# Graph convolution of a GNN and FFN stack: rows scattered and added in DRAM, replaced by edges sorted on the chip and rows gathered

**Profile.** The page is one execution under the profiler, slowest core; times in us unless marked ns, Lnnn a source line. Parts: engine busy times, 40 slices in busy tenths (PEclk is TensorE's granted clock), DMA queues, the critical chain, the costliest instruction groups (busy, mean ns, idle before and its releaser), DMA issues. The chain is left out here.

```text
span 9041.3 us, 133065 instructions
## 1 busy us (share of the span) xinstructions
PE 5807.4 (64%) x24071; PEld 4153.5 (46%) x24072; DVE 4958.8 (55%) x12526; ACT 3472.5 (38%) x10389; POOL 5762.5 (64%) x4943
## 2 busy tenths in 40 slices
PE   0656656666665665388477777777647777777762
PEld 0444444444444443277255555454435554555542
DVE  6663333333333333413677777777757777777765
ACT  0012222222222221032166666666536666666641
POOL 1048888888888888200277777777537777777750
PEclk9566666666666666699667777777767767677766
DMA  2236666666666666800344444444434444444442
GB/s 71 101 37 69 69 70 70 70 70 69 69 70 70 69 70 69 146 12 0 106 134 135 135 135 137 135 135 134 98 90 134 136 136 134 134 135 134 134 86 59
DMA packets 551854, 874.13 MB, mean 97 GB/s; under 512 B 102088, under 2 KB 420742, under 8 KB 551332
## 3 DMA queue, kind: packets, MB, share of 16 engines
q0 software_dynamic: 421520, 677.37, 41.4%
q1 hardware_dynamic: 129972, 193.68, 6.8%
HBM read 603.66 MB, written 268.59 MB: 96 GB/s over the span
## 5 line engine op out<-in xcount | busy, mean ns | idle before, releaser
L1302 POOL DMA_INDIRECT gat_feat<-feat_table,gat_idx x3232 | 3110.5, 962 | 1788.3 <-issue 1564.2
L549 POOL DMA_INDIRECT acc<-gcn_msg,gcn_idx x1616 | 2554.5, 1581 | 501.3 <-issue 408.8
L1640 PE MATMUL bank<-gat_feat,gat_hot 128*128 128x260 f32 x6464 | 2480.5, 540 | 110.1 <-ACT gat_hot L1332 49.9
L1640 PEld LDWEIGHTS bank<-gat_feat,gat_hot 128*128 128x128 f32 x6464 | 1611.7, 266 | 537.8 <-DVE acc L1522 137.4
L1522 DVE TENSOR_TENSOR acc<-bank,acc 128x260 f32 x3232 | 1359.6, 421 | 653.4 <-PE bank L1640 542.6
L642 PE MATMUL bank<-h,gcn_spread 128*128 x3232 | 1384.2, 603 | 380.5 <-ACT gcn_spread L599 380.5
L642 PEld LDWEIGHTS bank<-h,gcn_spread 128*128 128x128 f32 x3232 | 936.5, 303 | 653.6 <-issue 462.4
L603 ACT COPY gcn_msg<-bank 128x512 f32<-128x512 f32 x808 | 434.3, 589 | 1808.2 <-POOLq L548 1737.1
L588 DVE TENSOR_SCALAR gcn_idx<-gcn_pick,gcn_spare 128x4 int32<-128x4 f32 x404 | 92.4, 229 | 1813.9 <-POOLq L548 1808.9
L1329 ACT ACTIVATE gat_away<-row,minus_rel 128x128 f32<-128x128 f32 x3232 | 1032.2, 390 | 108.9 <-PE bank L1640 54.5
L1352 ACT ACTIVATE gat_feat<-gat_feat 128x64 f32<-128x64 f32 x3232 | 790.0, 332 | 0.0
(11 more groups left out here) (296 smaller groups left out, 6101.7 us busy)
## 6 DMA issues: line engine op xcount, KB each, us to landing
gat_hot_t<-rel_rows SPq DMA_DIRECT2D x202, 512.0 KB
gat_feat<-feat_table,gat_idx POOLq DMA_INDIRECT x3232
acc<-gcn_msg,gcn_idx POOLq DMA_INDIRECT x1616, 3.8
acc<-zero SPq DMA_DIRECT2D x4, 6400.0 KB, 41.3
h<-acc POOLq DMA_DIRECT2D x40, 640.0 KB, 9.7
feat_table<-acc SPq DMA_DIRECT2D x2, 6500.0 KB, 22.5
gat_masks<-mask_rows SPq DMA_DIRECT2D x808, 16.0 KB
x_table<-x SPq DMA_DIRECT2D x1, 6400.0 KB, 20.3
```

The lines of the kernel that those rows point to most:

```text
L549: nc.gpsimd.indirect_dma_start(out=T.acc[k], in_=msg[:, s, k], in_offset=None, compute_op=ALU.add, out_offset=bass.IndirectOffsetOnAxis(ap ...
L1302: nc.gpsimd.indirect_dma_start(out=feat[:, r, w], out_offset=None, in_=T.feat, in_offset=bass.IndirectOffsetOnAxis(ap=idx[:, r * CH + w:r ...
L1640: nc.tensor.matmul(S.bank[k % GROUP][:, 0:ROW], hot[:, s % 2, (k % GROUP) * P:(k % GROUP + 1) * P], feat[:, r, k], start=True, stop=True). ...
```

**Timings so far.**

- time, median of 3 runs: 9051.25 us (9050.22 to 9055.48)
- the profiled execution: 9042.96 us, span 9041.3 us
- POOL busy: 5762.5 us, 64% of the span
- PE busy: 5807.4 us, 64%
- DVE busy: 4958.8 us, 55%
- ACT busy: 3472.5 us, 38%
- indirect DMAs with addition, POOL: 1616
- indirect gathers of the attention layers, POOL: 3232

**Computes.**

```python
edge_index = jnp.stack([src, dst])
x = x + _L0_gnn_ref(_layernorm(x), edge_index, W, b)
# in _L0_gnn_ref:
deg = jnp.zeros((N,)).at[src].add(1.0)
dinv = deg ** (-0.5)                        # self loops are added to the lists
coef = dinv[src_sl] * dinv[dst_sl]
agg = jax.ops.segment_sum(x[dst_sl] * coef[:, None], src_sl, num_segments=N)
return jax.nn.relu(agg @ W.T + b)
```

**Modification.** The accumulators in DRAM, `gcn_scatter` and their clearing go. Instead `edge_keys` makes a key of each edge from `src` and `dst`, `sort_keys` sorts all keys (128 x 1664) on the chip, and `gcn_stream` gathers the rows of `dst` from a table in DRAM for 1616 windows of sorted edges, sums each window with a one-hot matmul, and adds the sum to its block in SBUF. The sort is bitonic: steps over columns of the tile run within each partition on DVE (a minimum and a maximum each), and between them PE transposes the tile so that partitions become columns; the tile is worked on in two parts, of 1024 and 640 columns. The windows of the attention layers are counted on ACT beside the degrees, and the rest of their making moves behind the sort (`finish_windows`). `gcn_out` reads its sums from SBUF.

```diff
+def edge_keys(nc, S, T, K, W, src, dst):
...
+                at = keys[here, 0:RAW_C]
+                st.then(V.tensor_scalar(at, raw[here, 0], 1 << 16, 13, ALU.bitwise_or, ALU.logical_shift_left))
+                st.mark(V.tensor_tensor(at, at, raw[here, 1], ALU.bitwise_or))
...
-                        dve.wait_ge(cnts, b)
-                        V.tensor_scalar(junk[0:RAW_P, :], dst_b[0:RAW_P, :], thr[0:RAW_P, bass.ds(b, 1)], 0.0,
-                                        ALU.is_lt, ALU.add, accum_out=cnt[0:RAW_P, bass.ds(b, 1)]).then_inc(cnts, 1)
...
+def degrees(nc, S, K, W):
...
             @block.scalar
             def _(act):
+                act.wait_ge(W.made, 4)
+                for b in range(1, NB):
+                    act.wait_ge(W.counted, b - 1)
+                    nc.scalar.activation(junk[0:RAW_P], W.dst_b[0:RAW_P], ACT.Sign, bias=W.thr[0:RAW_P, b:b + 1], scale=-1.0,
+                                         accum_out=W.cnt[0:RAW_P, b:b + 1]).then_inc(W.counted, 1)
...
+                pe.wait_ge(W.counted, NBLK)
+                nc.tensor.matmul(S.bank[2][:, 0:NB], S.ones[:], W.cnt[:], start=True, stop=True).then_inc(W.summed, 1)
...
+def find_windows(nc, S, W, dve, st, t):
...
+def halves(t, span, h, mirror=False):
+    x = t[:, span[0]:span[1]].rearrange("p (b two h) -> p b two h", two=2, h=h)
+    return x[:, :, 0], x[:, :, 1, ::-1] if mirror else x[:, :, 1]
...
+PARTS = ((0, 8 * P), (8 * P, COLS))
+PIECES = tuple(tuple((c, min(c + 512, b)) for c in range(a, b, 512)) for a, b in PARTS)
+MERGES = range(8, 18)
...
+def sort_keys(nc, S, T, K, W):
...
+            @block.vector
+            def _(dve):
+                V = nc.vector
...
+                def pair(src, dst, span, h, mirror=False, done=None):
+                    lo, hi = halves(src, span, h, mirror)
+                    to_lo, to_hi = halves(dst, span, h, mirror)
+                    for to, op in ((to_lo, ALU.min), (to_hi, ALU.max)):
+                        ins = V.tensor_tensor(to, lo, hi, op)
+                        ins.then_inc(done, 1) if done else st.mark(ins)
+                def first_lanes():
+                    for q in range(2):
+                        at = 0
+                        for k in range(1, 8):
+                            for h in (1 << j for j in reversed(range(k))):
+                                st.wait()
+                                done = lanes_done[q] if (k, h) == (7, 1) else None
+                                pair(t[at], t[1 - at], PARTS[q], h, mirror=(h == 1 << (k - 1)), done=done)
+                                at = 1 - at
+                def columns(k, q):
+                    b, steps = 1 << (k - 7), k - 7
+                    for j, piece in enumerate(PIECES[q]):
+                        if b > piece[1] - piece[0]:
+                            continue
+                        dve.wait_ge(cols_in[q], (k - 8) * 2 + (j + 1))
+                        dve.wait_ge(to_cols[q], turn_count(k, q, j, 1))
+                        lo, _ = halves(n[0], piece, b // 2)
+                        _, hi = halves(flipped_bank(q, j), (0, piece[1] - piece[0]), b // 2, mirror=True)
+                        to_lo, to_hi = halves(n[1], piece, b // 2, mirror=True)
+                        last = steps == 1 and j == len(PIECES[q]) - 1
+                        for to, op in ((to_lo, ALU.min), (to_hi, ALU.max)):
+                            ins = V.tensor_tensor(to, lo, hi, op)
+                            ins.then_inc(cols_done[q], 1) if last else st.mark(ins)
...
+                    for s in range(2, steps + 1):
+                        h = b >> s
+                        if s == 2:
+                            dve.wait_ge(cols_in[q], (k - 8) * 2 + 2)
+                        st.wait()
+                        span = PARTS[q] if q == 0 or h < P else (8 * P, 12 * P)
+                        pair(n[(s - 1) % 2], n[s % 2], span, h, done=cols_done[q] if s == steps else None)
+                def lanes(k, q):
+                    for j, piece in enumerate(PIECES[q]):
+                        dve.wait_ge(lanes_in[q], (k - 8) * 2 + (j + 1))
+                        lo, _ = halves(t[0], piece, P // 2)
+                        _, hi = halves(kept_bank(q, j), (0, piece[1] - piece[0]), P // 2)
+                        to_lo, to_hi = halves(t[1], piece, P // 2)
+                        st.mark(V.tensor_tensor(to_lo, lo, hi, ALU.min))
+                        st.mark(V.tensor_tensor(to_hi, lo, hi, ALU.max))
+                    for s in range(2, 8):
+                        st.wait()
+                        pair(t[(s - 1) % 2], t[s % 2], PARTS[q], P >> s, done=lanes_done[q] if s == 7 else None)
+                find_windows(nc, S, W, dve, Steps(dve, found), find)
+                first_lanes()
...
+                    for q in range(2):
+                        columns(k, q)
+                    for q in range(2):
+                        lanes(k, q)
+                dve.wait_ge(cols_in[0], len(MERGES) * 2 + 2)
+                dve.wait_ge(to_cols[1], turns_before(18, 1) + 2)
...
+                st.mark(V.tensor_copy(n[0][:, 1152:1536], n[1][:, 1152:1536]))
+                st.wait()
+                pair(n[0], n[1], (0, 1536), 256)
+                st.wait()
+                pair(n[1], n[0], (0, 1536), 128)
+                for s in range(5, 12):
+                    st.wait()
+                    pair(n[(s - 1) % 2], n[s % 2], (0, COLS), 2048 >> s)
+                st.wait()
+                key = n[1].bitcast(I32)[:, 0:N_WIN]
+                lo = t[1].bitcast(I32)[:, 0:N_WIN]
+                st.mark(V.tensor_scalar(S.gidx[:], key, 8191, None, ALU.bitwise_and))
+                st.mark(V.tensor_scalar(S.gblk[:], key[0:1], 20, 63, ALU.logical_shift_right, ALU.bitwise_and))
+                st.then(V.tensor_scalar(lo, key, 13, P - 1, ALU.logical_shift_right, ALU.bitwise_and))
+                st.then(V.tensor_scalar(S.minus_lo[:], lo, -1.0, None, ALU.mult))
...
+            @block.scalar
+            def _(act):
+                def flip(k, q):
+                    act.wait_ge(lanes_done[q], (k - 7) * 2)
+                    of = t[0 if k == 8 else 1]
+                    by_block = lambda x, piece: x[:, piece[0]:piece[1]].rearrange("p (g l) -> p g l", l=P)
+                    for piece in PIECES[q]:
+                        nc.scalar.copy(by_block(flipped, piece), by_block(of, piece)[:, :, ::-1]).then_inc(flips[q], 1)
...
+                def take_lanes(k, q):
+                    for j, piece in enumerate(PIECES[q]):
+                        act.wait_ge(to_lanes[q], (k - 8) * 2 + (j + 1))
+                        lo, _ = halves(kept_bank(q, j), (0, piece[1] - piece[0]), P // 2)
+                        to, _ = halves(t[0], piece, P // 2)
+                        nc.scalar.copy(to, lo).then_inc(lanes_in[q], 1)
+                for k in MERGES:
...
+            @block.tensor
+            def _(pe):
+                def turn(bank, base, of, blocks, done):
+                    for g in blocks:
+                        at = (g - base) * P
+                        last = nc.tensor.transpose(bank[:, at:at + P], of[:, g * P:(g + 1) * P], S.ident[:])
+                    last.then_inc(done, 1)
+                def turn_cols(k, q):
+                    pe.wait_ge(lanes_done[q], (k - 7) * 2)
+                    for j, f in turns(k, q):
+                        piece = PIECES[q][j]
+                        blocks, base = turned_blocks(k, piece)[f], piece[0] // P
+                        if f:
+                            pe.wait_ge(flips[q], (k - 8) * 2 + (j + 1))
+                            turn(flipped_bank(q, j), base, flipped[:], blocks, to_cols[q])
+                        else:
+                            turn(kept_bank(q, j), base, t[0 if k == 8 else 1], blocks, to_cols[q])
+                def turn_lanes(k, q):
+                    pe.wait_ge(cols_done[q], (k - 7) * 2)
+                    for j, piece in enumerate(PIECES[q]):
+                        base = piece[0] // P
+                        turn(kept_bank(q, j), base, n[(k - 7) % 2], range(base, piece[1] // P), to_lanes[q])
...
+def finish_windows(nc, S, T, W):
...
-def gcn_scatter(nc, S, T, y, zero, cleared):
...
+def gcn_stream(nc, S, T, agg, kept):
...
+            @block.gpsimd
+            def _(pool):
+                def gather(lap, r):
...
+                            w = s * GROUP + k
+                            nc.gpsimd.indirect_dma_start(
+                                out=feat[:, r, w], out_offset=None, in_=T.y,
+                                in_offset=bass.IndirectOffsetOnAxis(
+                                    ap=idx[:, r * CH + w:r * CH + w + 1].bitcast(U32), axis=0),
+                            ).then_inc(got[r][s], 16)
...
+                def make_hot(lap, r, s):
+                    g = (lap * LAPS + r) * SLOTS + s
+                    act.wait_ge(sum_out, g * GROUP + GROUP)
+                    act.wait_ge(hot_made, g + 1)
```

(208 more changed lines are left out.)

536 lines of the change are left out of this document (238 added, 298 removed).

**Estimate beforehand.** The prediction took POOL's indirect DMAs to bound the kernel where the change acts. It summed 9051 - 1005 (stream) - 40 (output) - 90 (counts) + 450 (sort) = 8366 us, said 8350 us for some overlap, range 8260 to 8460 us.

**After the run.** Change in run time: -10.0%.

The kernel takes 8144.9 us after the change (median of 4 runs, 8140.36 to 8151.64) and 9050.74 us before it (median of 4 runs taken with them); the ratio is 0.900, 95% interval [0.8985, 0.9016]. The profiled execution spans 8138.3 us, 903 us less than the 9041.3 us of before. The 8144.9 us lie 115 us under the lower end of the predicted range.

What follows compares the result with a forecast made beforehand.

Steps and rivals of the forecast that it cites:

- the main term: Scatter replaced by gathers: 1616 windows at 1.264 us, as in attention, take 2040 us in place of 3047, giving 1005 back.
- The strongest rival: Gather stream: with matmul and addition no faster than 1.85 us a window, about 9370 us; slower by over 0.2% given 0.03.
- the counts leave DVE: Ahead of the stream: the 49 counts of 92 us move from DVE to ACT, beside the degrees, 90 us less.
- The second: The added sort, all on the path: 165 passes of 400 us plus 50 us of other work, 450 us more.
- The forecast's other 50 us: In the sort: split first operations, transposes that DVE waits for and the reading of the windows add 50 us.
- step from 8366 to 8350 us for overlap: In the sort's passes: a little of the time may overlap from one operation to the next, so 8350 us, not 8366.
- The third: Output stage: it no longer waits for accumulators and the projection alone sets the pace, an estimated 40 us less.

**Why the prediction was wrong in its range, and what it had right.**

**The direction and the main term were right.** The forecast said that the scatter is bound by POOL at 1.85 us a window (on average it was 1.89), and that the new gathers would run at the 1.264 us of those in the attention layers. They ran at 1.25 us: over 1616 windows 1027 us came back where 1005 us were forecast. The main cause of the 10% is that the indirect DMAs of the new kernel no longer add. The old scatter asked each DMA to add its rows to those in DRAM, and such an instruction took POOL 1.58 us on average, against 0.95 us for the gathers, which only copy. With that one argument taken off the old scatter (its sums then left out) the kernel took 8149 us in place of 9047 us, without any sort or gather; with it put on the new gather, the new kernel took 9107 us in place of 8145 us. The price does not go by the bytes: at 128 columns a row in place of 256 an adding instruction still took 1.55 us, and a copying one still 0.94 us. No run changed the number of rows. The forecast read the two durations off the trace and did not ask what made them differ; the number came out right because the gather in the trace, a copying one, had the same form as the new one. That was luck as far as the cause goes.

In the Trainium skill, DMA: Bandwidth & Descriptors, section "SWDGE vs HWDGE vs iDMA", accumulation during a DMA is tied to the path whose descriptors GpSimd makes in software. The traces agree as far as the engine goes: every adding DMA here is issued by POOL, and the difference of 0.6 us lies in POOL's instruction. Why adding costs more there is open. The traces show 96 more packets for each window of 128 rows, in the scatter and in the gather alike, but 16 fewer in a copying gather of half rows did not shorten its instruction.

**The strongest rival fell.** It said that the random gather with its chain of matmul and addition would run no faster than 1.85 us a window. It ran at 1.25 us. In 1800 us of it PE waited 745 us for gathers, and POOL 4.6 us for another engine; with half the bytes gathered POOL kept its 1.25 us a window.

**The step that failed first: "the counts leave DVE" as the only saving ahead of the stream.** The forecast moved the 49 counts of edges to ACT and took 90 us off for them. All that runs ahead of the stream, but for the sort, became 178 us shorter. The counting was 100 us (92 us busy and 8 us between). The term left out, put at nothing, was the clearing of the four accumulators in DRAM: 56 us of issue on SP, in which the trace has 0.00 us of work on all five engines, and 25.6 MB in front of a small transfer for which DVE then waited 17 us. With the clearing alone moved beside the counting of the degrees, the old kernel took 8975.4 us in place of 9046.7 us, 71 us less. The remaining 7 us are a balance of larger pieces that the forecast left out too: DVE no longer waits 33 us for the gathers of the windows' edges, which the sort now hides, nor about 16 us for the load of the nodes; but it starts on the edges 25 us later, and waits 17 us for the copying of the rows. The clearing was to be seen before the change, in the 72.6 us for which DVE stood idle ahead of the stage of the links.

**The second: the sort was mis-sized, 450 us forecast and 375 us measured.** The forecast put 165 passes at 2.4 us. A pass over the 1664 columns, in two parts, takes 1.33 + 0.93 = 2.26 us: the second operation of a pair starts about 0.1 us before the first has ended (0.69 us each, 1.29 us for both). 165 such passes are 373 us. The forecast's other 50 us, for transposes, split operations and the reading of the windows, are nearly not there: the reading takes 5 us; DVE waits 3.6 us in all, as it works on one part while the other is transposed; and a first pass after a transpose, in four operations that read PSUM, takes 1.44 us on the larger part in place of 1.33. Shorter passes at the end (2.00 us over all columns in one piece) and in merges that leave columns out make up for these. The forecast's step from 8366 to 8350 us for overlap named the right cause for 16 us of the 75. The sort stands nearly whole on the path: without it the kernel took 7790 us, 355 us less, of which 335 us came ahead of the stream.

The Trainium skill, VectorE: DVE Perf Modes, in the section on the TRN2 errata, gives (N+151)/0.96 ns for a float32 operation on two tensors, which is 691 ns at 512 columns. The trace agrees for one operation (0.69 us), and shows that two in a row take 1.29 us, not 1.38.

**The third: the output stage**, forecast 40 us shorter, was 74 us shorter, with the layer norm behind it. DVE waited 51 us for the accumulators ahead of its first five blocks, and 5.8 us at that place after the change; ahead of later blocks it waited again, seven times 4.1 to 4.7 us. The estimate had set too little for the two together.

The four errors point the same way: 22 us in the stream, 88 ahead of it, 75 in the sort and 34 in the output stage. Together these 219 us are, within 2 us, the distance between the sum of 8366 us and the 8144.9 us measured; a range of about 100 us either way had no room for them.

**What to carry to other kernels.**

An indirect DMA of 128 rows that adds cost POOL 1.54 to 1.58 us, one that copies 0.94 to 1.02 us, in a scatter as in a gather; halving the rows from 1024 to 512 bytes took at most 0.03 us off. Where POOL sets the pace, an addition moved out of the DMA to an idle engine is worth about 0.6 us each, and pays for a good deal of preparation (here a sort of 375 us against the 1027 us that came back). When a change removes a buffer in DRAM, count what fed and cleared it too: look for the idle time of the other engines while one engine issues large transfers. Ahead of adding up passes, take the distance from start to start of such operations in a trace, not their durations.

**What was not expected of the hardware.**

- The addition shows as packets: 155,136 more on POOL's queue, the same number for 1616 scatters into DRAM and for 1616 gathers into SBUF, and no fewer when the added rows are half as long. A copying gather of half rows has 16 packets fewer for each window than one of whole rows.
- Half the bytes in a copying gather changed next to nothing for POOL (0.944 against 0.946 us an instruction, while the DMA share fell from 0.36 to 0.20).
- Of the 26 gathers of the windows' edges, 22 took 1.02 or 1.03 us each while DVE sorted; nearly all took 0.94 or 0.95 us when DVE was idle, in the kernel without the sort:

```profile
356.71 1.03 POOL L409 DMA_INDIRECT windows_line_i<-edge_dst,windows_idx  x1 [0.30 <-issue]
358.04 1.02 POOL L409 DMA_INDIRECT windows_line_i<-edge_dst,windows_idx  x1 [0.30 <-issue]
```

```profile
356.42 0.94 POOL L409 DMA_INDIRECT windows_line_i<-edge_dst,windows_idx  x1 [0.30 <-issue]
357.67 0.94 POOL L409 DMA_INDIRECT windows_line_i<-edge_dst,windows_idx  x1 [0.30 <-issue]
```

The Trainium skill, SBUF — State Buffer, section "SBUF: two separate sides", says that VectorE and GpSimd share a pair of ports, which an operation of VectorE with two inputs in SBUF takes for its whole length against a GpSimd operation that reads SBUF. The trace agrees with it in direction alone: in this stretch all operations of DVE take two inputs from SBUF, and POOL lost 0.08 us for a gather. A stop for a whole operation of DVE (0.69 us) is not seen, and three of the first gathers took 0.94 to 0.97 us beside the same kind of operation, so that the ports are the cause is not shown.
